# Reordering copies at the start and at the entry of the second layer of a two-layer attention kernel

### What is the reference?

```python
# layer 0: x is (4, 256, 1024)
Bm, Cm, Dm = Wb @ x, Wc @ x, Wd @ x
S = softmax(Bm^T @ Cm)                        # 1024 x 1024 for each image
x = gamma * (Dm @ S^T) + x
# layer 1: 4 heads of 64 channels
hn = group_norm(x, 32 groups) * gamma1 + beta1
q, k, v = wq @ hn + bq, wk @ hn + bk, wv @ hn + bv
attn = softmax(q^T @ k * 64 ** -0.5)          # 1024 x 1024 for each image and head
out = x + wp @ (attn @ v) + bp
```

### What was edited?

It has four parts, and no arithmetic changes. At the start, `a0` and `a1` are copied out ahead of the wait for the later weights' load, and the splits of the weights stand in another order among those of the projections. In the tail of layer 0's last image, ScalarE takes the exponential of layer 1's first tile ahead of the copy of chunk 5; VectorE takes the row maximum of that tile ahead of the statistics of the last output, and subtracts for chunk 5 only behind the row maximum of the second tile. In layer 1's first image, TensorE runs chunk 7 ahead of the transposes of the second tile, where it ran behind them.

```diff
--- before.py
+++ after.py
@@ -204,6 +204,9 @@
 GN_SETS = [(0, IMAGES - 1), (IMAGES - 1, IMAGES)]
 WEIGHTS = ["b", "c", "d", "q", "k", "v", "p"]
 LATER_WEIGHTS = WEIGHTS[2:]
+
+
+LEAD_IN = [("a0", None), ("a1", None), (None, "d"), ("a2", "q"), ("a3", "k"), (None, "v"), (None, "p")]
 
 
 def products(his, los):
@@ -635,11 +638,13 @@
                 nc.scalar.activation(wk_hi[:, ct, :], acc[:, ct, 0:C], ACT.Copy).then_inc(acc_high, 1)
             x_part_high(0, 0)
             x_part_high(0, 1)
-            act.wait_ge(later_loaded, 16)
-            for name, w in zip(FIRST_A, LATER_WEIGHTS):
-                a_high(plan_first_a, name)
-                weight_high(w)
-            weight_high(LATER_WEIGHTS[-1])
+            for name, w in LEAD_IN:
+                if name is not None:
+                    a_high(plan_first_a, name)
+                if w == LATER_WEIGHTS[0]:
+                    act.wait_ge(later_loaded, 16)
+                if w is not None:
+                    weight_high(w)
 
             def chunk_high(plan, name, i):
 
@@ -675,7 +680,7 @@
                         high(d_part(d_hi, n), plan, f"d{n}")
                 for name in ends(TAIL0_LAST if last else TAIL0):
                     n = int(name[-1])
-                    if name == "s1":
+                    if name == "s0":
                         exp(T1_BASE, 0)
                     elif name.startswith("t"):
                         trans(n)
@@ -906,10 +911,11 @@
                                         ALU.subtract).then_inc(acc_evac, 1)
             x_part_low(0, 0)
             x_part_low(0, 1)
-            for n, (name, w) in enumerate(zip(FIRST_A, LATER_WEIGHTS)):
-                a_low(plan_first_a, name, KT + n + 1)
-                weight_low(w)
-            weight_low(LATER_WEIGHTS[-1])
+            for name, w in LEAD_IN:
+                if name is not None:
+                    a_low(plan_first_a, name, KT + FIRST_A.index(name) + 1)
+                if w is not None:
+                    weight_low(w)
             dve.wait_ge(vec_loaded, 16)
             nc.vector.tensor_scalar(bq8[:, :], vec[:, BQ:BQ + 2], QSCALE, None, ALU.mult).then_inc(w_split, 1)
 
@@ -939,6 +945,9 @@
                     nc.vector.scalar_tensor_tensor(y_out[:, a, :], acc[:, plan.bank(f"av{a}"), :],
                                                    vec[:, GAMMA:GAMMA + 1], y_out[:, a, :],
                                                    ALU.mult, ALU.add).then_inc(acc_evac, 1)
+
+                def stats(a):
+
                     dve.wait_ge(acc_evac, EVAC_CREDIT + plan.number(f"av{a}") + 1)
                     col = ((i * KT + a % 2) * 2 + a // 2) * 6
                     nc.vector.bn_stats(y_stats[:, bass.ds(col, 6)], y_out[:, a, :]).then_inc(y_ready, 1)
@@ -967,12 +976,18 @@
                 recip(t0, T0_IMAGE - 1)
                 if last:
                     norm_low(3)
-                for name in ends(TAIL0_LAST if last else TAIL0):
+                order = ends(TAIL0_LAST if last else TAIL0)
+                if last:
+
+                    order = [name for name in order if name != "next_qk5"] + ["next_qk5"]
+                for name in order:
                     n = int(name[-1])
                     if name.startswith("s"):
                         if n == 1:
                             recip(T1_BASE, 0)
                         row_max(T1_BASE, n)
+                        if n == 0:
+                            stats(3)
                     elif name.startswith("t"):
                         trans_low(t0, n)
                         if name == "t7" and not last:
@@ -980,6 +995,9 @@
                                 x_part_low(i + 1, half)
                     elif name.startswith("av"):
                         result(n)
+
+                        if not last or n < 3:
+                            stats(n)
                     elif name.startswith("next_a"):
                         a_low(plan, name, highs + plan.until(name, KINDS0))
                     else:
@@ -1349,7 +1367,7 @@
                         scores1(i, t1, s + LAG)
                     elif not plan.last:
                         scores1(i + 1, t1 + T1_IMAGE, s + LAG - T1_IMAGE)
-                    groups_first = plan.last and s >= T1_IMAGE - 2
+                    groups_first = plan.last and s >= T1_IMAGE - 2 or plan.first and s == 1
                     if groups_first:
                         run_groups(plan, STEPS1[s], i, t1)
                     if plan.last and s == T1_IMAGE - 1:
```

### What does the profiler show before the change?

The page is one execution under the profiler, slowest core; times in us unless marked ns, Lnnn a source line. Parts: engine busy times, 40 slices in busy tenths (PEclk is TensorE's granted clock), DMA queues, the critical chain, the costliest instruction groups (busy, mean ns, idle before and its releaser), DMA issues.

```text
span 707.9 us, 11729 instructions
## 1 busy us (share of the span) xinstructions
PE 698.0 (99%) x3924; PEld 595.2 (84%) x3924; DVE 536.6 (76%) x876; ACT 454.5 (64%) x820; POOL 230.1 (33%) x216
## 2 busy tenths in 40 slices
PE   7999999999999999999999999999999999999997
PEld 6888888888888887888888888888988888888886
DVE  4665365456547738899888899888889988889996
ACT  4552254145225516799778789777778878778884
POOL 0120021012003302466332446424356533334431
PEclk9999999999999999999999999999999999999999
DMA  8000310040030174600357300165401155501001
GB/s 282 1 2 31 108 40 15 30 133 0 30 114 35 38 187 112 171 1 1 76 134 170 98 32 31 47 163 127 140 15 45 44 122 123 128 16 45 1 31 59
DMA packets 29096, 52.69 MB, mean 74 GB/s; under 512 B 3456, under 2 KB 5760, under 8 KB 29056
## 3 DMA queue, kind: packets, MB, share of 16 engines
q1 hardware_dynamic: 29056, 52.19, 26.7%
HBM read 18.62 MB, written 8.39 MB: 38 GB/s over the span
## 4 chain that ended last, share of the span: by engine, by line
PE 91%; DVE 3%; ACT 3%; DMA 1%; issue 1%; SPq 0%; DVEq 0%; ACTq 0%
PE acc L1107 45%; PE scores L1107 27%; PE trans L1141 18%; DMA w_later<-in_wlater 1%; DVE negmax L791 1%; ACT prob L598 1%; DVE pt_lo L809 1%; ACT pt_hi L608 1%; DVE o_sum L1010 0%; DVE rsum L796 0%; ACT o_sum L712 0%; SPq L387 0%; SPq L382 0%; DVE y_res L1019 0%; DVE a_lo L893 0%
## 5 line engine op out<-in xcount | busy, mean ns | idle before, releaser
L507 POOL TENSOR_SCALAR prob<-prob,rsum 128x1024 f32<-128x1024 f32 x159 | 179.7, 1131 | 428.8 <-DVE rsum L796 428.8
L608 ACT ACTIVATE pt_hi<-trans 128x512 fp32r<-128x512 f32 x320 | 174.6, 595 | 129.3 <-PE trans L1141 128.4
L791 DVE TENSOR_REDUCE negmax<-scores 128x1 f32<-128x1024 f32 x160 | 194.4, 1215 | 44.5 <-PE scores L1107 43.5
L809 DVE TENSOR_TENSOR pt_lo<-trans,pt_hi 128x512 fp32r<-128x512 f32 x320 | 204.7, 682 | 7.2 <-ACT pt_hi L608 6.7
L598 ACT ACTIVATE prob<-scores,negmax 128x1024 f32<-128x1024 f32 x160 | 179.2, 1120 | 27.0 <-DVE negmax L791 25.5
L1141 PEld LDWEIGHTS trans<-ident,prob 128*128 128x128 f32 x1280 | 147.3, 140 | 27.7 <-issue 2.9
L1141 PE MATMUL trans<-ident,prob 128*128 128x128 f32 x1280 | 168.0, 273 | 1.5 <-DVE pt_lo L809 1.1
L1107 PE MATMUL scores<-k_st,q_st 128*128 128x512 f32 x512 | 137.7, 391 | 0.0
L1107 PEld LDWEIGHTS scores<-k_st,q_st 128*128 128x128 f32 x512 | 95.9, 188 | 20.8 <-ACT prob L598 0.2
L1107 PE MATMUL acc<-pt_hi,v_st 128*128 128x512 f32 (+1 forms) x264 | 106.8, 407 | 0.6 <-DVE pt_lo L809 0.6
L1107 PE MATMUL acc<-pt_lo,v_st 128*128 128x512 f32 (+1 forms) x264 | 101.0, 385 | 0.0
(11 more groups left out here) (121 smaller groups left out, 891.9 us busy)
## 6 DMA issues: line engine op xcount, KB each, us to landing
k_st<-qk SPq DMA_DIRECT2D x64, 256.0 KB, 4.8
q_st<-qk SPq DMA_DIRECT2D x64, 128.0 KB, 2.4
x_raw<-in_x SPq DMA_DIRECT2D x8, 512.0 KB, 6.7
y_out<-in_x SPq DMA_DIRECT2D x16, 256.0 KB, 3.8
y_scratch<-y_out SPq DMA_DIRECT2D x16, 256.0 KB, 2.0
y_in<-y_scratch SPq DMA_DIRECT2D x4, 1024.0 KB, 8.0
y_res<-y_scratch SPq DMA_DIRECT2D x16, 256.0 KB, 3.6
out<-y_res SPq DMA_DIRECT2D x16, 256.0 KB, 2.1
```

Source lines behind the costliest of these rows:

```text
L507: nc.gpsimd.tensor_scalar(p, p, rsum[:, t % 2:t % 2 + 1], 1.0, ALU.mult, ALU.mult)\
L608: nc.scalar.activation(pt_block(pt_hi, (t // 4) % 2, t, h), trans[:, h, :].rearrange("p (j n) -> p j n", n=P), ACT.Copy).then_inc(pt_high, 1)
L791: nc.vector.tensor_reduce(negmax[:, t % 2:t % 2 + 1], scores[:, t % 2, :], AX_X, ALU.max, negate=True).then_inc(max_ready, 1)
L809: nc.vector.tensor_tensor(pt_block(pt_lo, slot, t, h), trans[:, h, :].rearrange("p (j n) -> p j n", n=P), pt_block(pt_hi, slot, t, h).bitc ...
```

### How long did it take before?

| | us |
|---|---|
| median of 3 runs | 709.95 (709.73 to 711.38) |
| the profiled execution | 709.9 |
| its span in the trace | 707.9 |
| TensorE matmul busy | 698.0 (99%) |
| VectorE busy | 536.6 (76%) |
| ScalarE busy | 454.5 (64%) |
| GpSimd busy | 230.1 (33%) |

### What happened to the run time?

Change in run time: -0.41%.

| | before | after |
|---|---|---|
| median us (5 runs each) | 710.14 (709.73 to 711.38) | 707.39 (707.15 to 707.90) |
| ratio, after to before | | 0.9959 (95% interval 0.9948 to 0.9970) |
| span of the profiled execution | 707.9 | 705.8 |

What follows compares the result with a forecast made beforehand. TensorE, busy 99% of the span, was taken as the bound. The start's 1.75 us plus 0.9 us at layer 1's entry made 2.65 us, so 709.95 - 2.65 = 707.3 us, range 706.4 to 708.6 us.

Steps and rivals of the forecast that it cites:

- the start: First projections: with a0 and a1 copied out before the weights' load wait, a2 starts sooner, saving about 1.75 us.
- the entry of layer 1: Layer 1's first tiles: softmax chain starts about 0.7 us earlier, chunk 7 fills a TensorE gap; counted as 0.9 us.
- The forecast's picture of the start: ScalarE held 2.73 us by the weights' load with a0 and a1 finished in both accumulators; TensorE waits 1.75 us.
- The step that failed: Third projection, a2: a0's copies end near 12.95 us, a1's last product at 12.98 us; a2 starts then, not at 14.73.
- TensorE's lead: Layer 1's entry: TensorE could win 1.1 to 1.7 us, but pays its lead over busy VectorE back at later transposes.
- The feared loss: Layer 1's head: late chunk 5 work delays ScalarE and transposes, the start's gain is lost, about 712.5 us; slower: chance 0.02.

### Why was the prediction right, and where its terms were off?

The forecast was 707.3 us, the measured median is 707.39 us: 2.75 us gained, where 2.65 us were forecast. The sum came out closer than its terms: the start was forecast at 1.75 us and gave 1.6 to 1.7 us, the entry of layer 1 was forecast at 0.9 us and gave 1.0 us by the traces. That the two misses cancel is luck.

**The main cause is the start.** Before, ScalarE waited 2.73 us for the later weights' load while the first projections filled the only two accumulator banks, and TensorE, 99% busy over the whole kernel, waited 1.75 us for a bank. With the start alone changed (the first two projections copied out ahead of that wait, and the splits of the weights in another order), the kernel took 708.79 us against 710.45 us before, 1.66 us less, 60% of the 2.75 us. The two changes at the start were not run apart; the timeline puts the gain on the copies, since the first one starts 1.64 us sooner (11.62 and not 13.26 us) and so does the third projection. In every trace with this part, layer 1's first scores come 1.55 to 1.62 us sooner, counted from the first projection, and layer 0 gave less than 0.1 us back, where the forecast had nothing. The forecast's picture of the start, two finished projections waiting all the while, was too simple: the first was finished at 11.58 us (10.84 + 0.74) and the second at 12.98 us (12.35 + 0.63), and the load ended the wait at 13.26 us. So of ScalarE's 2.73 us only 1.64 us could be won; the forecast went by TensorE's wait and was not misled.

**The start's term was a little too large**: 1.75 us forecast, 1.6 us by the traces. The step that failed took the third projection to start as soon as the first one's low part is subtracted and the second one's products are done, at 12.98 us. In the trace of the whole change, run again, the subtraction ends at 12.94 us (12.25 + 0.69) and the projection starts at 13.09 us, 0.15 us on; in the kernel before the same step took from 14.58 us (13.89 + 0.69) to 14.73 us. This hop from VectorE's end to TensorE's start was in the trace of the kernel before and was counted on one side only. The Trainium skill, Perfetto Trace Analysis, section DVE / Act Engine Instruction, says that the recorded window ends at the write's acknowledgement and that the semaphore's propagation comes after it; the 0.15 us between the two records agree with that.

**The entry of layer 1 is the second part: 1.0 us** by the traces (2.71 us gained with it, 1.69 us without) and 1.3 us by the medians (707.48 us with it, 708.79 us without, on one chip), where 0.9 us were forecast. The forecast named the right reason: what lasts is how far the softmax chain moved, not how long TensorE's gap was. It didn't work out the size: it had that chain 0.6 to 0.7 us forward and counted 0.9 us. Counted from the first scores, the first row maximum starts 0.49 us sooner (1.11 us behind them, before 1.60), since the statistics no longer stand ahead of it (it now waits 0.15 us for the scores themselves, so not all of their 0.69 us comes back), and the exponential 0.74 us sooner (2.37 us, before 3.11); the further 0.25 us come from chunk 5's copy no longer standing ahead of it on ScalarE. These 0.74 us are found again unchanged at the sixth scores. TensorE's idle time doesn't show them: from the first to the sixth scores it was idle for 1.09 us before and 0.85 us after, only 0.24 us less. The other 0.50 us lie in what the records count as busy, 13.49 us before and 12.99 us after for the same work.

**Chunk 7 in TensorE's gap gained nothing that can be told from noise.** The forecast had it fill the 0.82 us gap at the second tile's transposes and said that TensorE's lead would be paid back; that held. With the gap filled but the old order on VectorE and ScalarE, the kernel took 708.93 us, against 708.79 us without either; with the new order but chunk 7 put back, 707.85 us (707.33 to 708.53 us), against 707.48 us (707.04 to 708.13 us) for all. The lead of 1.2 us that the move gives at the fifth scores was gone by the sixth, and the third tile's transposes waited 0.85 us in place of the second's. The forecast put TensorE's lead there at 1.1 to 1.7 us; with the new order it was 1.92 us, for 0.74 us that lasted.

**VectorE's work is on the path at this place**, shown by halving the row maxima of eight tiles there: the start alone then came to 2.64 us under the kernel before and not 1.66 us, and by the traces the whole change to 3.64 us and not 2.71 us (by the medians 3.09 against 2.97 us, a difference that the noise hides). A shorter row maximum both leaves VectorE more time and brings the exponential forward, and no run tells these two apart. The idea that this relief would let more of the entry's gain through is not borne out: by the traces the entry is worth 0.90 us with it and 1.02 us without (3.64 less 2.74, 2.71 less 1.69), by the medians 0.45 and 1.31 us.

**The feared loss did not come.** Chunk 5's late subtraction and restacking were to hold up ScalarE at chunk 7 and end near 712.5 us, a figure that was not worked out. In the trace after, ScalarE copies chunk 7 right behind the exponential, with no wait:

```profile
277.48 0.21 ACT L601 ACTIVATION_READ_ACCUMULATOR prob<-scores,negmax 128x1 f32 x1
277.57 0.70 ACT L655 ACTIVATE qk<-acc,vec 128x512 fp32r<-128x512 f32 x1
```

**What stays open.** Behind the sixth scores every changed kernel gains a further 0.14 us or more over the one trace of before, and the whole change 0.35 to 0.40 us. Whether the difference of about 0.2 us is chunk 7's can't be told: the medians with and without its move differ by 0.37 us, inside the spread of their executions. It isn't won at the entry: counted from the first projection, the transposes of layer 1's nineteenth tile start at 316.17 us with the move and at 316.16 us without it (318.54 us before), and the two part only behind that. The moves on VectorE and on ScalarE were not run apart either; their shares of 0.49 and 0.25 us are read from the timeline.

### What carries over to other kernels?

Where the busiest engine waits, ask for the last thing that its releaser itself waited for: an engine that stands at a load while finished work lies in full buffers is a gain for the asking, and here nearly all of it lasted (1.64 us at the wait, 1.55 to 1.62 us one layer on). A gap of the busiest engine that is filled with later work was no gain here, where another chain set the pace; the gap opened one tile on. Count how far that other chain moves, and take that as the gain, measured between the starts of instructions and not by idle time.

### What did the runs show of the hardware that was not expected?

How soon the start is done differs between executions: the first projection started between 9.71 and 10.32 us in the eight traces, with the same instructions ahead of it. Of the widest difference 0.28 us came from a load that landed later; the rest came from the first folding products on TensorE, the first of which took 0.58 us and not 0.39 us at a granted clock of 1.00 in both traces, for a reason that stays open. The stretch from the start of the last addition on VectorE differs too: 3.4 to 3.5 us to the end of the span in six traces, 4.3 us in two (the start alone, and the start with chunk 7: spans of 707.5 and 707.1 us, with the last additions at 703.24 and 702.77 us). Either is as large as the effects in question here, so spans of single traces mislead, while stretches between landmarks inside them agree to 0.07 us where the kernels are the same.

A wait of TensorE can cost more than its idle time shows. The same work from layer 1's first to its sixth scores was recorded as 13.49 us busy with two waits in it and as 12.99 us busy with one.
